# Distance attention on one core: another order of the work of TensorE and VectorE, and the batches written out

## What was changed

TensorE's and VectorE's lists for a batch were loops over groups, and are now written out as one list each, in another order, with one order of the ring to match. Scores come singly or in short runs among the turns, turns start earlier (the first of group g-1 stands among the scores of heads 2 and 3 of group g, the others among scores of group g+1), and the small work is spread out singly between scores, turns and weighted sums. `clamp` can take some of a head's four tiles, so that VectorE's other work stands between them. The lists of ScalarE and GpSimd keep their order. All five engines' loops over batches are written out, with constants in place of register values. The same work is done in all.

The diff, cut to its core (the middle of the two lists goes on in the same manner, and the order of the ring, `order`, lists the same sequence):

```diff
-        heads = lambda g, i: [("s", g, i, q) for q in range(TPB)]
-        turned = [("ot", j) for j in range(TPB)]
-        back = lambda j: [("tb", j), ("y", j)]
+        heads = lambda g, i, *qs: [("s", g, i, q) for q in qs]
...
-        assert LOOP % 3 == 0
...
-        def batches(eng, body):
-            body((None, 0), True, False)
-            with eng.Fori(0, (B - 2) // 2) as r:
-                body((r, 1), False, False)
-                body((r, 2), False, False)
-            body((None, B - 1), False, True)
+        def batches(body):
+            for b in range(B):
+                body((None, b), b == 0, b == B - 1)
...
-                own, par = ago(b, -1), b[1] % 2
+                own, prior = ago(b, -1), ago(b, 1)
-                for g in range(NG_H):
-                    (b1, g1), (b2, g2) = earlier(b, g, 1), earlier(b, g, 2)
-                    has1, has2 = g >= 1 or not first, g >= 2 or not first
-                    par2 = (par - (g < 2)) % 2
-                    score(b, b, g, 2, 0)
-                    score(b, b, g, 2, 1)
-                    score(b, b, g, 2, 2)
-                    if has2:
-                        weigh_v(b2, g2, par2, 0)
-                    score(b, b, g, 2, 3)
-                    score(b, b, g, 3, 0)
-                    if has2:
-                        weigh_v(b2, g2, par2, 1)
-                    score(b, b, g, 3, 1)
-                    if has2:
-                        weigh_v(b2, g2, par2, 2)
-                    score(b, b, g, 3, 2)
-                    if has2:
-                        weigh_v(b2, g2, par2, 3)
-                    score(b, b, g, 3, 3)
-                    if has1:
-                        turn_block(b1, g1, 0)
-                        turn_block(b1, g1, 1)
...
+                def scores(g, i, *qs):
+                    for q in qs:
+                        if g < NG_H:
+                            score(b, b, g, i, q)
+                        elif prep:
+                            score(b, own, g, i, q)
+
+                def turned(g, u):
+                    if g >= 0:
+                        turn_block(b, g, u)
+                    elif out:
+                        turn_block(prior, g + NG_H, u)
+
+                def weigh(g, kb):
+                    if g >= 0:
+                        weigh_v(b, g, b[1] % 2, kb)
+                    elif out:
+                        weigh_v(prior, g + NG_H, prior[1] % 2, kb)
+
+                scores(0, 2, 0)
+                weigh(-2, 0)
+                scores(0, 2, 1, 2, 3)
+                turned(-1, 0)
+                scores(0, 3, 0)
+                weigh(-2, 1)
+                scores(0, 3, 1)
+                weigh(-2, 2)
+                scores(0, 3, 2, 3)
+                scores(1, 0, 0)
+                turned(-1, 1)
+                if prep:
+                    turn_rows(b, own, 0)
+                    turn_rows(b, own, 1)
+                weigh(-2, 3)
+                scores(1, 0, 1, 2)
+                if prep:
+                    project(b, 0)
+                scores(1, 0, 3)
+                scores(1, 1, 0)
+                turned(-1, 2)
+                scores(1, 1, 1)
+                turned(-1, 3)
+                turned(-1, 4)
+                scores(1, 1, 2)
+                turned(-1, 5)
+                scores(1, 1, 3)
+                turned(-1, 6)
+                scores(1, 2, 0, 1)
+                turned(-1, 7)
...
+                scores(3, 3, 3)
+                weigh(1, 2)
+                if out:
+                    out_turn_back(b, 1)
+                if prep:
+                    project_v(b, 2)
+                scores(4, 0, 0)
+                if out:
+                    out_project(b, 0)
+                scores(4, 0, 1)
+                weigh(1, 3)
+                if out:
+                    out_project(b, 1)
+                scores(4, 0, 2)
+                turned(2, 2)
+                scores(4, 0, 3)
+                turned(2, 3)
+                scores(4, 1, 0)
+                turned(2, 4)
+                scores(4, 1, 1)
+                turned(2, 5)
+                if out:
+                    out_turn_back(b, 2)
+                scores(4, 1, 2)
+                turned(2, 6)
+                if out:
+                    out_turn_back(b, 3)
+                turned(2, 7)
+                scores(4, 1, 3)
+                if out:
+                    out_project(b, 2)
+                    out_project(b, 3)
+                if prep:
+                    project_v(b, 3)
...
-            batches(pe, body)
+            batches(body)
...
-            def clamp(b, own, g, i):
+            def clamp(b, own, g, i, qs=range(TPB)):
 
                 gg = g % NG_H
-                reach(dve, tr_done, at(own, NG_H * NU, (gg - 2) * NU + 2 * i + 2))
-                for q in range(TPB):
+                if 0 in qs:
+                    reach(dve, tr_done, at(own, NG_H * NU, (gg - 2) * NU + 2 * i + 2))
+                for q in qs:
...
+                def clamps(g, i, *qs):
+                    if g < NG_H:
+                        clamp(b, b, g, i, qs)
                     elif prep:
-                        clamp(b, own, 4, 0)
-                    if prep and g == 2:
-                        other_lengths(b, own)
-                    if prep and g == 0:
-                        take_projection(b, own, 1)
-                    if out and g == 1:
-                        for j in range(TPB):
-                            norm_rows(b, prior, j)
-                    if out and g == 2:
-                        add_rows(b, prior, 0)
-                        add_rows(b, prior, 1)
-                        take_turned(b, 2)
-                        take_turned(b, 3)
-                    if g < NG_H - 1:
-                        clamp(b, b, g + 1, 1)
-                    elif prep:
-                        clamp(b, own, 4, 1)
-                    if prep and g == 1:
-                        take_projection(b, own, 3)
+                        clamp(b, own, g, i, qs)
+
+                def sums(g):
+                    if g >= 0:
+                        take_sums(b, g)
+                    elif out:
+                        take_sums(prior, g + NG_H)
+
+                clamps(0, 2, 0, 1, 2, 3)
+                clamps(0, 3, 0, 1, 2, 3)
+                clamps(1, 0, 0)
+                if prep:
+                    take_rows(b, 0)
+                    take_rows(b, 1)
+                clamps(1, 0, 1)
+                sums(-2)
+                clamps(1, 0, 2)
+                if prep:
+                    take_projection(b, own, 0)
+                clamps(1, 0, 3)
+                clamps(1, 1, 0, 1, 2, 3)
+                clamps(1, 2, 0, 1, 2, 3)
+                clamps(1, 3, 0, 1, 2, 3)
+                clamps(2, 0, 0, 1)
+                if prep:
+                    take_projection(b, own, 1)
+                clamps(2, 0, 2)
+                sums(-1)
+                clamps(2, 0, 3)
...
```

More of the change, by code:

```diff
@@ L1344, in distance_attention_stage @@
         NU = 2 * HPT
-        heads = lambda g, i: [("s", g, i, q) for q in range(TPB)]
-        turned = [("ot", j) for j in range(TPB)]
-        back = lambda j: [("tb", j), ("y", j)]
+        heads = lambda g, i, *qs: [("s", g, i, q) for q in qs]
         def order(prep, out):
             put = lambda on_it, uses: uses if on_it else []
[L1352 to L1359, removed]
+            r = heads(0, 2, 0, 1, 2, 3) + heads(0, 3, 0, 1, 2, 3) + heads(1, 0, 0)
+            r += put(prep, [("trx", 0)] + [("trx", 1)])
+            r += heads(1, 0, 1, 2)
+            r += put(prep, [("pj", 0)])
+            r += heads(1, 0, 3) + heads(1, 1, 0, 1, 2, 3) + heads(1, 2, 0, 1, 2, 3) + heads(1, 3, 0, 1, 2, 3) + heads(2, 0, 0, 1)
+            r += put(prep, [("pj", 1)])
+            r += heads(2, 0, 2, 3)
+            r += put(prep, [("pj", 2)])
+            r += put(out, [("ot", 0)])
+            r += heads(2, 1, 0)
+            r += put(out, [("ot", 1)])
+            r += heads(2, 1, 1, 2, 3) + heads(2, 2, 0, 1)
+            r += put(prep, [("v", 0)])
+            r += heads(2, 2, 2, 3) + heads(2, 3, 0, 1)
+            r += put(out, [("ot", 2)])
+            r += heads(2, 3, 2, 3)
+            r += put(prep, [("pj", 3)] + [("v", 1)])
+            r += put(out, [("tb", 0)])
+            r += heads(3, 0, 0, 1, 2)
+            r += put(prep, [("len",)])
+            r += put(out, [("ot", 3)])
+            r += heads(3, 0, 3) + heads(3, 1, 0, 1, 2, 3) + heads(3, 2, 0, 1, 2, 3) + heads(3, 3, 0, 1, 2, 3)
+            r += put(out, [("tb", 1)])
+            r += put(prep, [("v", 2)] + heads(4, 0, 0))
+            r += put(out, [("y", 0)])
+            r += put(prep, heads(4, 0, 1))
+            r += put(out, [("y", 1)])
+            r += put(prep, heads(4, 0, 2, 3) + heads(4, 1, 0, 1))
+            r += put(out, [("tb", 2)])
+            r += put(prep, heads(4, 1, 2))
+            r += put(out, [("tb", 3)])
+            r += put(prep, heads(4, 1, 3))
```

(183 more changed lines are left out.)

65 lines of the change are left out of this document (removed).

## What the kernel has to compute

```python
def _L0_attn_b_ref(x, wq, bq, wk, bk, wv, bv, wo, bo):
    ...
    q = _heads(x @ wq.T + bq, B, N, H, hd)
    k = _heads(x @ wk.T + bk, B, N, H, hd)
    v = _heads(x @ wv.T + bv, B, N, H, hd)
    q2 = jnp.sum(q * q, axis=-1)
    k2 = jnp.sum(k * k, axis=-1)
    qk = jnp.einsum('bhid,bhjd->bhij', q, k)
    d2 = jnp.maximum(q2[..., :, None] + k2[..., None, :] - 2.0 * qk, 1e-12)
    attn = jax.nn.softmax(-jnp.sqrt(d2), axis=-1)
    out = jnp.einsum('bhij,bhjd->bhid', attn, v)
    out = out.transpose(0, 2, 1, 3).reshape(B, N, D)
    return out @ wo.T + bo
...
x = x + _L0_attn_b_ref(_layernorm(x, axis=-1), ...)
```

## Baseline

| what | before |
|---|---|
| median of 3 runs | 2596.36 us (2585.06 to 2603.59) |
| the profiled execution: its own time | 2597.25 us |
| its span in the trace | 2595.3 us |
| first and last `score` of this stage | 871.6 us and 1581.3 us |
| TensorE (PE) matmuls, busy over the span | 2229.5 us (86%) |
| VectorE (DVE) | 1796.4 us (69%) |
| ScalarE (ACT) | 1407.1 us (54%) |
| GpSimd (POOL) | 1154.9 us (44%) |

### Its profile

How to read it: one execution, slowest core, us unless ns; L and a number is a source line. 1 busy time by engine, 2 the same in 40 slices (tenths; PEclk the granted TensorE clock), 3 DMA queues, 4 the chain that set the end, 5 groups by cost and what they waited for, 6 DMA issues and landing times. The chain is left out here.

```text
span 2595.3 us, 56547 instructions
## 1 busy us (share of the span) xinstructions
PE 2229.5 (86%) x20912; PEld 1611.9 (62%) x20912; DVE 1796.4 (69%) x4432; ACT 1407.1 (54%) x2159; POOL 1154.9 (44%) x1181
## 2 busy tenths in 40 slices
PE   7957777777899888988989888899798979999979
PEld 4535555566797554554555555798566946666659
DVE  6657788777667667767777764797453747767765
ACT  4532222222342387877888886556210667777655
POOL 4339999991101267656756753000463013223220
PEclk9979999889899799999999999999999989999999
DMA  5464545551100121111111120000000100000001
GB/s 179 143 184 141 150 137 152 149 151 49 56 1 30 41 67 53 61 54 53 56 48 58 53 67 17 20 1 2 15 1 5 34 1 1 1 1 1 1 1 66
DMA packets 158740, 149.10 MB, mean 57 GB/s; under 512 B 21440, under 2 KB 141376, under 8 KB 155392
## 3 DMA queue, kind: packets, MB, share of 16 engines
q1 hardware_dynamic: 138704, 105.51, 13.8%
q0 software_dynamic: 3456, 23.07, 2.7%
q10 hardware_dynamic: 16304, 16.83, 2.2%
HBM read 100.51 MB, written 40.63 MB: 54 GB/s over the span
## 5 line engine op out<-in xcount | busy, mean ns | idle before, releaser
L1830 POOL TENSOR_SCALAR a_dist<-a_dist,a_mq 128x512 f32<-128x512 f32 x512 | 356.8, 725 | 126.1 <-ACT a_mq L1767 126.1
L1873 DVE TENSOR_SCALAR_CACHE_REDUCE a_dist<-a_ring 128x512 f32<-128x512 f32 x512 | 332.0, 686 | 94.9 <-PE a_ring L1516 93.4
L1757 ACT ACTIVATE a_pT<-a_psT 128x1024 f32<-128x1024 f32 x256 | 258.3, 1025 | 92.1 <-PE a_psT L1528 84.3
L1528 PE MATMUL a_psT<-ident,a_dist 128*128 128x128 f32 x2048 | 264.5, 276 | 18.0 <-ACT a_pT L1757 17.8
L1751 ACT ACTIVATE a_dist<-a_dist 128x2048 f32<-128x2048 f32 x128 | 236.9, 1902 | 51.6 <-DVE a_dist L1873 48.7
L1528 PEld LDWEIGHTS a_psT<-ident,a_dist 128*128 128x128 f32 x2048 | 233.5, 142 | 50.0 <-issue 20.1
L1516 PE MATMUL a_ring<-a_stack 102*128 102x512 bf16 x512 | 184.9, 398 | 61.0 <-DVE a_dist L1873 36.5
L1516 PEld LDWEIGHTS a_ring<-a_stack 102*128 102x128 bf16 x512 | 47.5, 98 | 234.9 <-DVE a_dist L1873 166.9
L3352 ACT ACTIVATE ds_wtm<-ds_wg,ds_par 128x256 f32<-128x256 f32 x64 | 29.1, 501 | 268.9 <-DVE ds_wg L3482 264.6
L1187 POOL TENSOR_TENSOR c_y<-c_prod 128x1024 f32<-128x1024 f32 x16 | 37.2, 2350 | 266.6 <-DVE c_prod L1221 265.0
L1541 PE MATMUL a_psO<-a_pT,a_va 128*32 128x512 f32 x1024 | 141.9, 628 | 2.3 <-ACT a_pT L1757 2.3
(11 more groups left out here) (450 smaller groups left out, 6296.6 us busy)
## 6 DMA issues: line engine op xcount, KB each, us to landing
a_stack<-a_parts_dram SPq DMA_DIRECT2D x384, 64.0 KB
a_parts_dram<-a_parts SPq DMA_DIRECT2D x32, 384.0 KB, 2.5
bf_w<-in_up_w_dram POOLq DMA_DIRECT2D x10, 1024.0 KB
bf_w<-in_down_w_dram POOLq DMA_DIRECT2D x10, 1024.0 KB
ds_nbg<-tok_nbk ACTq DMA_DIRECT2D x128, 64.0 KB
feat_v<-di_part SPq DMA_DIRECT2D x16, 256.0 KB, 2.6
tok_nbk<-di_nbk SPq DMA_DIRECT2D x16, 256.0 KB, 2.9
feat_k<-di_part SPq DMA_DIRECT2D x16, 256.0 KB, 3.5
```

Source lines behind the costliest of these rows:

```text
L1528: last = turn(psT[:, u % 2, kb, q * P:(q + 1) * P], dist[:, g % 2, i, q, k * P:(k + 1) * P], core.ident[:])
L1757: a(pT[:, u // 2, u % 2], psT[:, u % 2], ACT.Exp).then_inc(exp_done, 1)
L1830: last = nc.gpsimd.tensor_scalar(d, d, -1.0, mq[:, g % 2, i, q:q + 1], ALU.mult, ALU.add)
L1873: ts(dist[:, gg % 2, i, q, :], ps[:], 1e-12, 3.0e38, ALU.max, ALU.min, accum_out=mq[:, gg % 2, i, q:q + 1]).then_inc(ring_out, 1)
```

## A guess before measuring

The prediction took TensorE to bound the kernel where the change acts. It summed 40 us of idle removed and 5 us from writing the batches out to 45 us saved, giving 2551 us, range 2510 to 2600.

## On the chip

Faster: a run takes 2.4% less time than it did.

The changed kernel takes 2536.53 us (median of four runs, 2521.20 to 2542.11) against 2595.05 us for the kernel before in the same comparison: a ratio of 0.9758, 95% interval 0.9730 to 0.9786. That is 58.5 us less. The profiled execution took 2535.92 us, with a span of 2534.1 us.

What follows compares the result with a forecast made beforehand.

Steps and rivals of the forecast that it cites:

- What bounds the stage: In the 530 us stretch, TensorE bounds the kernel; its 46.1 us idle before scores is mostly three full ring banks awaiting VectorE.
- How much of the idle goes: Over the whole stage, TensorE has about 77 us of idle before scores, projections and turns; somewhat more than half goes, 40 us.
- Writing the batches out: At the batch loop's three turns, up to 3.0 us each, partly counted already, writing out adds 5 us of saving.
- The way to the other side: Turns closer or earlier than ScalarE's exponentials wait for buffers: 33 us over 32 groups, 2629 us; slower by over 1%: 0.09.

## Afterwards

### Why the prediction was right, and where its sizes were off

The sum of 45 us saved gave 2551 us; 58.5 us were saved. The time fell because the new order, taken whole, leaves TensorE almost nothing to wait for. In four batches of the stage TensorE's idle time went from 39.8 us to 3.0 us, and the batch from 92.4 to 80.4 us. The whole kernel went from 2595.05 to 2536.53 us.

**What bounds the stage.** The prediction held that TensorE bounds it and that its idle time before scores is mostly a full ring, three PSUM banks that VectorE hasn't drained. The traces show it: 31.2 us of the 39.8 us in four batches were waits on VectorE, and none of those is left. No matmul, clamp or root went away: ScalarE's and VectorE's busy time in four batches are the same within 1% (298.3 and 297.4 us; 270.4 and 268.8 us).

**How much of the idle goes.** The prediction said 77 us in the stage, and that somewhat more than half would go, 40 us. From its first score to its last weighted sum the stage had 88.2 us of idle, and 58.8 us of it went, two thirds; in the four batches in its middle it was 92%. So this term was too small. The new order isn't only better at the ring: it also keeps ScalarE's exponentials out of TensorE's way, which a mere spreading of work doesn't do (below).

**Writing the batches out.** The prediction gave it 5 us, for three gaps of up to 3.0 us at the loop's turns. The trace of before has two such gaps, 3.0 and 2.4 us. The old order with its batches written out took 2584.78 us, about 11 us less than before (interval of the ratio 0.9943 to 0.9973), so the term was half the measured size; which part of the 11 us comes from where stays open. It is still the smaller part: the order gave the other 48 us or so.

**A term that wasn't in the sum: the clock.** TensorE's busy time fell by 11.0 us in four batches, and by 16.1 us in the stage, although the matmuls are the same. The granted clock was 0.98 of 2.4 GHz over those batches before and 1.00 after; 2% of 369.5 us is about 7 us, which is an estimate of the clock's part in the 11.0, spent in short stretches at 1.2 GHz. The rest isn't settled; one score alone counts as busy for 0.39 us and two in a row for 0.60 us, so gaps also swell busy time a little. How a gap can be paid twice shows in one place of the kernel before, in VectorE's and TensorE's timeline (L1888 is VectorE's cast of a projection, L1516 the score, L1541 the weighted sum):

```profile
1194.52 3.59 DVE L1888 CAST a_parts<-a_raw 128x512 bf16<-128x512 f32 x1
...
1194.87 1.06 PE L1541 MATMUL a_psO<-a_pT,a_va 128*32 128x512 f32 x8
...
1199.50 1.22 PE L1516 MATMUL a_ring<-a_stack 102*128 102x512 bf16 x2 [3.57 <-DVE a_dist L1873]
...
1200.65 1.94 PE L1541 MATMUL a_psO<-a_pT,a_va 128*32 128x512 f32 x8
```

The cast, 0.43 us as a rule, was held up here (last section) and the clamps stood behind it. TensorE waited 3.57 us, and the weighted sum behind the gap took 1.94 us where the one ahead of it took 1.06. The Trainium skill, in "TensorE: Matmul & The Clock Gate", section "What's actually happening", has TensorE's clock go by how busy the engine has lately been, 1.2 GHz when it has idled and 2.4 GHz when it has been kept busy; by that, the trace agrees.

**Luck in the total.** In the two profiles the stage became 74.9 us shorter, and the first score stood 14.5 us later, in layers that the change leaves alone. The forecast had neither the full gain of the stage nor the late start, and the two misses partly cancel in the 58.5 us.

**The way to the other side.** The prediction named it: ScalarE keeps its old list, and turns that come too early for its exponentials would cost about 33 us, 2629 us in all. In the change this did not happen: TensorE waited on exponentials for 1.9 us in four batches, and for 18.1 us over the stage, where it had been 20.1. But such waits came with either half of the new order alone. With the new places of scores, turns and sums but the small work in its old clumps the kernel took 2639.17 us, and TensorE waited 30.7 us on exponentials in four batches; with the old places and the small work spread it took 2608.48 us, with 18.5 us of such waits. In the second of these the waits on VectorE fell by as much, so TensorE's idle in the stage was that of the old order written out (85.7 and 84.6 us), and its loss lies in 11.8 us more busy time at a lower granted clock (0.95 and 0.97). In the change the small work stands where it fills the gap. This is ScalarE between the exponentials of two groups, in the changed kernel (L1845 exponential, L1839 root of distances, L1855 root of minima):

```profile
1070.12 1.03 ACT L1845 ACTIVATE a_pT<-a_psT 128x1024 f32<-128x1024 f32 x1 [0.28 <-PE a_psT L1548]
1071.17 1.28 ACT L1839 ACT_TABLE_LOAD   x1
1072.46 7.32 ACT L1839 ACTIVATE a_dist<-a_dist 128x2048 f32<-128x2048 f32 x4
1079.69 0.20 ACT L1855 ACTIVATE a_mq<-a_mq 128x16 f32<-128x16 f32 x1
1079.91 1.28 ACT L1845 ACT_TABLE_LOAD   x1
1081.20 1.02 ACT L1845 ACTIVATE a_pT<-a_psT 128x1024 f32<-128x1024 f32 x1
```

and TensorE in the same time (L1548 turn, L1536 score, L1561 weighted sum, L1579 projection, L1603 output turn):

```profile
1074.72 1.04 PE L1548 MATMUL a_psT<-ident,a_dist 128*128 128x128 f32 x8
1075.60 0.38 PE L1536 MATMUL a_ring<-a_stack 102*128 102x512 bf16 x1
1075.86 1.98 PE L1579 MATMUL a_ring<-a_xnT,a_wqk 128*128 128x512 f32 x4
1077.77 1.92 PE L1561 MATMUL a_psO<-a_pT,a_va 128*32 128x512 f32 x16
1079.63 0.60 PE L1536 MATMUL a_ring<-a_stack 102*128 102x512 bf16 x2
1080.07 1.88 PE L1579 MATMUL a_ring<-a_xnT,a_wqk 128*128 128x512 f32 x4
1081.90 0.63 PE L1603 MATMUL a_ring<-ident,bf_down 128*128 128x128 f32 x4
1082.37 1.07 PE L1548 MATMUL a_psT<-ident,a_dist 128*128 128x128 f32 x8
```

Two projections and an output turn keep TensorE at work until the first exponential is done, at 1082.22 us, and the third turn follows without a gap. When the second projection and that output turn alone were moved behind the next turns, TensorE waited 2.1 us at the third turn in every one of four batches, and the kernel took 2558.40 us, about 20 us of the gain lost. The wait is 8.4 us of the 20.4 us that four batches lost; 5.6 us are new waits on VectorE, most of them behind a cast that was held up, and 6.4 us longer busy time. Put back ahead of that turn in the clumped kernel, together with the first projection, they took 9.9 us of waits on exponentials out of four batches there, and the kernel fell from 2639.17 to 2603.44 us. So this mechanism is shown from both sides; that this last effect, about 40 us, was more than twice the 17 us of the wait itself in seven batches is only in part accounted for (6.8 us less busy time in four batches at a higher clock, and 18.0 us ahead of the stage in the two profiles).

### What to carry to other kernels

Here, work that needs nothing from the chain was worth most where the busiest engine would otherwise wait for another engine's turnaround; find that turnaround in the timeline (here table load, four roots, table load and one exponential, about 11 us), and count whether enough independent work stands in it. Waits move between engines: halving those on one engine saved nothing twice here, as they came back as waits on another, so an order with small buffers has to be judged as a whole and by the pace of a whole batch. After this change TensorE is busy for 318.7 of 321.7 us, so in the middle of the stage another order has little left to save; whether fewer or shorter matmuls would help wasn't tried.

### What the runs showed of the hardware that wasn't expected

- A cast of VectorE from 128x512 float32 to bfloat16, SBUF to SBUF, 0.43 us as a rule, took 3.57 and 3.59 us in two batches of the kernel before, and 3.54 to 3.55 us in three with its batches written out. With two pieces of small work of the changed kernel moved, one cast took 2.27 to 2.29 us in each of six batches. In the first case GpSimd ran one instruction straight after another until 1011.04 us, and the cast, begun at 1007.75, ended at 1011.32, 0.28 us behind them; in the kernel with two pieces moved GpSimd's row ended at 1185.48 and the cast at 1185.76, again 0.28 us. That GpSimd held it up is argued from this timing alone; no run took GpSimd away. The Trainium skill, in "SBUF — State Buffer", section "Who interferes with whom", says that casts in one of VectorE's faster modes and GpSimd's instructions exclude each other from a shared port for as long as an instruction runs; that the cast stands still fits, but GpSimd's instructions here take 0.7 to 1.1 us each, and the cast waited out several in a row. In the changed kernel none was held so: the longest of its 32 such casts took 0.75 us.
- Gaps of 2 to 3.6 us in an otherwise busy TensorE came with slower matmuls behind them in some batches and not in others: with the old order and the small work spread, the same turn behind the same gap of 3.5 us took from 1.06 to 1.94 us. The kernel with the new order and the small work in clumps, with gaps of up to 2.5 us, shows a granted clock of 0.96 over four batches and 336.0 us of busy time for matmuls that take 318.7 us at 1.00.
